# Attention logits from split factors, with one logits tile and one pooling slab, in a strided 3x3 outlook-attention kernel

## What was changed

- The logits' weights are split once, in the statistics phase, into `wah` (rounded to float32r by ScalarE) and `wal` (the rest, by GpSimd). The room for them comes from three other tiles.
- `pool_out` writes the scaled sums to `sums`, a second activation on ScalarE copies them to `ph` as float32r, and a new VectorE subtraction, `pooled_lo`, writes the rest to `pl`. It runs in step t for column t+4, between `x_lo` and `softmax_in`.
- `logits` runs 12 float32r matmuls of 324 columns in place of 4 plain float32 ones.
- `tl` has one buffer in place of two: `softmax_in` of a column waits for the store of the probabilities of the column before. `slab` has one buffer in place of two; its sum goes to the two-deep `sums`.
- The temporaries of the statistics lie in other tiles, and the first two loads of x wait until the statistics are stored.

```diff
-        wa = sb("wa", [P, 2, NA])
+        wah = sb("wah", [P, 2, NA], F32R)
+        wal = sb("wal", [P, 2, NA], F32R)
...
-        tl = sb("tl", [P, 2, NA])
+        tl = sb("tl", [P, NA])
...
-        slab = sb("slab", [P, 2, 2, 2 * C])
+        slab = sb("slab", [P, 2, 2 * C])
+        sums = sb("sums", [P, 2, C])
...
-        pooled = sb("pooled", [P, 2, 2, P])
+        ph = sb("ph", [P, 2, 2, P], F32R)
+        pl = sb("pl", [P, 2, 2, P], F32R)
...
+            sp.wait_ge(s_std, 32)
             load_x(0)
             load_x(1)
-            sp.wait_ge(s_std, 32)
...
+            pool.wait_ge(s_wah, 1)
+            nc.gpsimd.tensor_tensor(wal[:], wat, wah[:].bitcast(F32), ALU.subtract).then_inc(s_wal, 1)
...
             def load_slab(t):
-                k, b = ring(t, 2), image(t)
-                wait(pool, s_um, lin(t, 1, -1))
+                b = image(t)
+                wait(pool, s_pa, lin(t, 2))
...
-                pool.dma_start(slab[:, k], src).then_inc(s_sl[k], 16)
+                pool.dma_start(slab[:], src).then_inc(s_sl, 16)
 
             def sum_slab(t):
                 k = ring(t, 2)
-                wait(pool, s_sl[k], pairs(t, 16, 16))
-                nc.gpsimd.tensor_tensor(slab[:, k, 0], slab[:, k, 0], slab[:, k, 1], ALU.add).then_inc(s_pa, 1)
+                wait(pool, s_sl, lin(t, 16, 16))
+                nc.gpsimd.tensor_tensor(slab[:, 0], slab[:, 0], slab[:, 1], ALU.add).then_inc(s_pa, 1)
+                wait(pool, s_pl, lin(t, 1, -1))
                 wait(pool, s_pa, lin(t, 2, 1))
-                nc.gpsimd.tensor_tensor(slab[:, k, 0, 0:C], slab[:, k, 0, 0:C], slab[:, k, 0, C:2 * C],
-                                        ALU.add).then_inc(s_pa, 1)
+                nc.gpsimd.tensor_tensor(sums[:, k], slab[:, 0, 0:C], slab[:, 0, C:2 * C], ALU.add).then_inc(s_pa, 1)
...
             def logits(t):
                 k = ring(t, 2)
-                wait(pe, s_pu, lin(t, 1, 1))
+                wait(pe, s_pl, lin(t, 1, 1))
                 wait(pe, s_sm, lin(t, SM, 1 - SM))
                 for n in range(2):
-                    for a in range(2):
-                        last = nc.tensor.matmul(psl[:, n, 0:NA // 2], pooled[:, k, a],
-                                                wa[:, a, n * (NA // 2):(n + 1) * (NA // 2)],
-                                                start=(a == 0), stop=(a == 1))
+                    terms = [(p_part, w_part, a) for a in range(2)
+                             for p_part, w_part in ((pl, wah), (ph, wal), (ph, wah))]
+                    for m, (p_part, w_part, a) in enumerate(terms):
+                        last = nc.tensor.matmul(psl[:, n, 0:NA // 2], p_part[:, k, a],
+                                                w_part[:, a, n * (NA // 2):(n + 1) * (NA // 2)],
+                                                start=(m == 0), stop=(m == len(terms) - 1))
                 last.then_inc(s_l, 1)
...
+            act.wait_ge(s_w3, 16)
+            nc.scalar.activation(wah[:], wat, ACT.Copy).then_inc(s_wah, 1)
...
                 for a in range(2):
-                    last = nc.scalar.activation(pooled[:, k, a], psx[:, a * P:(a + 1) * P], ACT.Identity,
+                    last = nc.scalar.activation(sums[:, k, a * P:(a + 1) * P], psx[:, a * P:(a + 1) * P], ACT.Identity,
                                                 scale=pscale[:, b, a:a + 1], bias=pbias[:, b, a:a + 1])
                 last.then_inc(s_pu, 1)
+                wait(act, s_pu, lin(t, 1, 1))
+                nc.scalar.activation(ph[:, k], sums[:, k].rearrange("p (a i) -> p a i", a=2), ACT.Copy).then_inc(s_ph, 1)
...
+            def pooled_lo(t):
+                k = ring(t, 2)
+                wait(dve, s_ph, lin(t, 1, 1))
+                nc.vector.tensor_tensor(pl[:, k], sums[:, k].rearrange("p (a i) -> p a i", a=2), ph[:, k].bitcast(F32),
+                                        ALU.subtract).then_inc(s_pl, 1)
+
             def softmax_in(t):
                 k = ring(t, 2)
-                lg = tl[:, k].rearrange("p (q f) -> p q f", q=Q)
+                lg = tl[:].rearrange("p (q f) -> p q f", q=Q)
                 wait(dve, s_l, lin(t, 1, 1))
-                wait(dve, s_as, lin(t, 16, -16))
...
+                wait(dve, s_as, lin(t, 16))
...
                 if present(t + 3):
                     x_lo(t + 3)
+                if present(t + 4):
+                    pooled_lo(t + 4)
+                if present(t + 3):
                     softmax_in(t + 3)
```

More of the change, by code:

```diff
@@ L32 @@
 KJ_AT = (1, 2, 0)
-W_DMAS = 6
+W_DMAS = 5
 ZEROED = 7
@@ L142, in build @@
             "p (a i j c) -> p a i j c", a=2, i=3, j=3)
+        wat = y3[:].rearrange("p k a j r -> p (k a j r)")[:, 0:2 * NA].rearrange("p (a f) -> p a f", a=2)
         avgm = half[:].rearrange("p q f -> p (q f)")[:, 0:P]
-        slabf = slab[:].rearrange("p k e f -> p (k e f)")
+        slabf = slab[:].rearrange("p e f -> p (e f)")
+        sumsf = sums[:].rearrange("p k c -> p (k c)")
         resf = res[:].rearrange("p k h f -> p (k h f)")
+        nb = STAT_TILES * 6
         bn = [f.rearrange("p (t k) -> p t k", k=6) for f in
[L147 to L151, removed]
+              (resf[:, n * nb:(n + 1) * nb] if n < 21 else slabf[:, (n - 21) * nb:(n - 20) * nb] if n < 31 else
+               sumsf[:, 0:nb] for n in range(GROUPS))]
+        mv = sumsf[:, nb:nb + 2 * GROUPS].rearrange("p (g k) -> p g k", k=2)
+        dev, vpart, gstd, mpart = (sumsf[:, nb + n * GROUPS:nb + (n + 1) * GROUPS] for n in range(2, 6))
         NS = B * (C + 1)
-        tlf = tl[:].rearrange("p k f -> p (k f)")
-        mean_c, rstd_c = (tlf[:, n * NS:(n + 1) * NS].rearrange("p (b c) -> p b c", b=B) for n in range(2))
+        xrf = xraw[:].rearrange("p k a r c -> p (k a r c)")
+        mean_c, rstd_c = (xrf[:, n * NS:(n + 1) * NS].rearrange("p (b c) -> p b c", b=B) for n in range(2))
         psv = ps("psv", [P, 2, 512])
@@ L168, in build @@
         s_wl = sem("s_conv_weights_lo")
+        s_w3 = sem("s_logit_weights")
+        s_wah = sem("s_logit_weights_hi")
+        s_wal = sem("s_logit_weights_lo")
         s_zero = sem("s_zeroed")
@@ L186, in build @@
         s_vg = [sem("s_vg0"), sem("s_vg1")]
-        s_sl = [sem("s_slab_loaded0"), sem("s_slab_loaded1")]
+        s_sl = sem("s_slab_loaded")
         s_pa = sem("s_slab_summed")
@@ L190, in build @@
         s_pu = sem("s_pooled_evacuated")
+        s_ph = sem("s_pooled_hi")
+        s_pl = sem("s_pooled_lo")
         s_l = sem("s_logits")
@@ L250, in _ @@
             stat_tiles(0)
-            sp.dma_start(wa[:], attn_wt.rearrange("(a p) f -> p a f", p=P)).then_inc(s_w, 16)
+            sp.dma_start(wat, attn_wt.rearrange("(a p) f -> p a f", p=P)).then_inc(s_w3, 16)
             sp.dma_start(wp[:], proj_wt.rearrange("(a p) o -> p a o", p=P)).then_inc(s_w, 16)
@@ L274, in store_probs @@
                 dst = bass.AP(scr.tensor, ring(t, 3) * SCR + NA, [[NA, P], [1, NA]])
-                sp.dma_start(dst, tl[:, k]).then_inc(s_as, 16)
+                sp.dma_start(dst, tl[:]).then_inc(s_as, 16)
             def load_probs(t):
@@ L319, in _ @@
         def _(pool):
-            nc.gpsimd.memset(tlf[:, 0:2 * NS], 0.0).then_inc(s_zero, 1)
-            nc.gpsimd.memset(y3[:], 0.0).then_inc(s_zero, 1)
+            nc.gpsimd.memset(xrf[:, 0:2 * NS], 0.0).then_inc(s_zero, 1)
             nc.gpsimd.memset(vzero[:], 0.0).then_inc(s_zero, 1)
@@ L327, in _ @@
             nc.gpsimd.memset(vtok[:, 0, 0:Q:3], 0.0).then_inc(s_zero, 1)
+            pool.wait_ge(s_wah, 1)
+            nc.gpsimd.tensor_tensor(wal[:], wat, wah[:].bitcast(F32), ALU.subtract).then_inc(s_wal, 1)
+            pool.wait_ge(s_wal, 1)
+            nc.gpsimd.memset(y3[:], 0.0).then_inc(s_zero, 1)
             pool.wait_ge(s_st, STAT_DONE)
@@ L487, in transpose_slab @@
                 for a in range(2):
-                    last = nc.tensor.transpose(psx[:, a * P:(a + 1) * P], slab[:, k, 0, a * P:(a + 1) * P], ident[:])
+                    last = nc.tensor.transpose(psx[:, a * P:(a + 1) * P], sums[:, k, a * P:(a + 1) * P], ident[:])
                 last.then_inc(s_um, 1)
@@ L573, in exp @@
                 wait(act, s_sm, lin(t, SM, 6))
-                nc.scalar.activation(tl[:, k], tl[:, k], ACT.Exp, scale=SCALE).then_inc(s_exp, 1)
+                nc.scalar.activation(tl[:], tl[:], ACT.Exp, scale=SCALE).then_inc(s_exp, 1)
             def pool_out(t):
@@ L668, in x_lo @@
                                         ALU.subtract).then_inc(s_lo, 1)
+            def pooled_lo(t):
[3 more added lines that the diff above has]
+                                        ALU.subtract).then_inc(s_pl, 1)
             def softmax_in(t):
                 k = ring(t, 2)
-                lg = tl[:, k].rearrange("p (q f) -> p q f", q=Q)
+                lg = tl[:].rearrange("p (q f) -> p q f", q=Q)
                 wait(dve, s_l, lin(t, 1, 1))
-                wait(dve, s_as, lin(t, 16, -16))
```

(5 more changed lines are left out.)

## The computation

```python
h, w = 128, 128                                   # x is [2, 256, 256, 256], NHWC; K = 3, stride 2, 8 heads of 32
xn = group_norm(x, groups=32)                     # over all positions of an image, no scale or shift
pooled = mean of xn over 2x2 blocks               # [B, 128*128, 256]
a = pooled @ attn_w.T + attn_b                    # the logits, 648 per position
a = softmax(a.reshape(B, h*w, 8, 9, 9) * 32**-0.5, axis=-1)
v = unfold(xn, 3x3, pad 1, stride 2)              # nine taps
v = einsum('blpi,poi->blpo', v, conv_w as [9, 256, 256])
o = einsum('bnlpq,bnlqd->bnlpd', a, v)            # per position and head, 9x9 by 9x32
y = fold(o, 3x3, pad 1, stride 2) @ proj_w.T + proj_b
return x + y
```

## The kernel as it stood

| | before |
|---|---|
| time, median of 3 runs | 4873.31 us |
| the profiled execution: its time | 4870.0 us |
| the profiled execution: its span | 4868.4 us |
| granted TensorE clock, mean | 0.997 |
| PE busy | 4375.4 us (90%) |
| DVE busy | 3705.2 us (76%) |
| ACT busy | 1592.5 us (33%) |
| POOL busy | 2272.9 us (47%) |
| DMA | 1180.41 MB, mean 242 GB/s |

### Its profile

How to read it: one execution, slowest core, us unless ns; L and a number is a source line. 1 busy time by engine, 2 the same in 40 slices (tenths; PEclk the granted TensorE clock), 3 DMA queues, 4 the chain that set the end, 5 groups by cost and what they waited for, 6 DMA issues and landing times.

```text
span 4868.4 us, 149590 instructions
## 1 busy us (share of the span) xinstructions
PE 4375.4 (90%) x56848; PEld 3614.2 (74%) x56848; DVE 3705.2 (76%) x6996; ACT 1592.5 (33%) x3334; POOL 2272.9 (47%) x1807
## 2 busy tenths in 40 slices
PE   0002999999999999999999999999999999999998
PEld 0001888888887888888888888888888888888886
DVE  7988677777777777777777877777777777777775
ACT  0001333333333333333333333333333333333332
POOL 0001455545544555555555555555544555555553
PEclk9999999999999999999999999999999999999999
DMA  9795888888888888888888888888888888888886
GB/s 360 310 358 183 227 238 239 240 239 241 236 239 228 237 238 237 240 238 239 241 236 238 233 240 239 238 239 240 235 239 234 238 239 238 241 238 239 236 239 172
DMA packets 1000849, 1180.41 MB, mean 242 GB/s; under 512 B 416581, under 2 KB 863945, under 8 KB 995785
## 3 DMA queue, kind: packets, MB, share of 16 engines
q1 hardware_dynamic: 715400, 607.59, 42.5%
q0 software_dynamic: 110656, 402.70, 25.0%
q10 hardware_dynamic: 174080, 160.50, 15.1%
HBM read 627.02 MB, written 220.18 MB: 174 GB/s over the span
## 4 chain that ended last, share of the span: by engine, by line
PE 83%; DMA 6%; DVE 6%; issue 2%; SPq 2%; ACT 0%; DVEq 0%; POOL 0%; ACTq 0%
PE psv L426 31%; PE psc L468 21%; PE psp L479 18%; PE psl L452 12%; DMA agvg<-in_x 4%; DMA agvg<-vtok 2%; SPq L231 2%; DVE res L617 2%; PE psx L488 1%; DVE slab L617 1%; DVE slab L624 1%; DVE half L692 1%; DVE agvg L653 0%; DVE tl L686 0%; DVEq L617 0%
## 5 line engine op out<-in xcount | busy, mean ns | idle before, releaser
L426 PE MATMUL psv<-wvh,xl 128*128 128x256 f32 (+1 forms) x3072 | 1222.9, 398 | 6.5 <-ACT vtok L562 4.2
L468 PE MATMUL psc<-agvg 126*32 126x78 f32 x40960 | 1153.6, 251 | 20.2 <-DMA agvg<-vtok 14.0
L468 PEld LDWEIGHTS psc<-agvg 126*32 126x32 f32 x40960 | 971.3, 112 | 191.1 <-issue 144.7
L369 POOL TENSOR_TENSOR res<-res,pb 128x1024 f32<-128x1024 f32 (+1 forms) x256 | 614.9, 2402 | 1039.8 <-DVE res L726 1022.1
L426 PE MATMUL psv<-wvl,xh 128*128 128x256 f32 (+1 forms) x3072 | 1037.9, 338 | 0.0
L426 PE MATMUL psv<-wvh,xh 128*128 128x256 f32 (+1 forms) x3072 | 1036.3, 337 | 0.0
L479 PE MATMUL psp<-wp,y 128*128 128x256 f32 x4096 | 994.2, 385 | 2.1 <-DVE res L726 2.1
L479 PEld LDWEIGHTS psp<-wp,y 128*128 128x128 f32 x4096 | 755.8, 189 | 149.4 <-issue 45.2
L566 ACT ACTIVATE vtok<-psv,vscale 128x256 f32<-128x256 f32 x768 | 363.9, 474 | 1237.8 <-PE psv L426 1237.6
L562 ACT ACTIVATE vtok<-psv,vscale 128x256 f32<-128x256 f32 x768 | 339.3, 476 | 1286.3 <-issue 887.8
L717 DVE TENSOR_TENSOR y<-psc,y 128x156 f32<-128x156 f32 x1016 | 296.5, 292 | 504.2 <-PE psc L468 493.7
(11 more groups left out here) (70 smaller groups left out, 3975.2 us busy)
## 6 DMA issues: line engine op xcount, KB each, us to landing
agvg<-in_x SPq DMA_DIRECT2D x32, 4096.0 KB, 12.5
slab<-in_x POOLq DMA_DIRECT2D x256, 512.0 KB, 6.3
xraw<-in_x SPq DMA_DIRECT2D x512, 256.0 KB, 5.0
res<-in_x POOLq DMA_DIRECT2D x254, 512.0 KB, 7.2
out_y<-res POOLq DMA_DIRECT2D x254, 512.0 KB, 4.2
agvg<-vtok ACTq DMA_DIRECT2D x1024, 126.0 KB
agvg<-vtok SPq DMA_DIRECT2D x1024, 126.0 KB
scr_probs<-tl SPq DMA_DIRECT2D x256, 324.0 KB
```

What stands on the lines that cost most here:

```text
L369: nc.gpsimd.tensor_tensor(tile, tile, pb[:].unsqueeze(1).unsqueeze(1).broadcast_to([P, 2, n, C]), ALU.add).then_inc(s_rb, 1)
L426: last = nc.tensor.matmul(psv[:, bank, at * C:(at + n) * C], x_part[:, k, 2 * a + row, first:first + P], w_part[:, a, ki, kj].rearrange("p ...
L468: last = nc.tensor.matmul(psc[part, s % 2, n // 4, 3 * GR * (g - g0):3 * GR * (g - g0 + 1)], vg[0:KP, k, g, n * HD:(n + 1) * HD], probs[:, n],
```

## Expected

TensorE was taken to set the pace at 17.1 us per column. From 4873 us, 125 us of saving came off and 7 us were added (5 for waits on v's moves, 2 for the start): 4755 us, range 4735 to 4805.

## On the chip

The edit cost 3.8% of the run time.

| | before | after |
|---|---|---|
| time, median | 4873.85 us (4 runs) | 5058.88 us (4 runs) |
| ratio, 95% interval | | 1.0377 [1.0359, 1.0395], slower |
| span of the profiled execution | 4868.4 us | 5055.3 us |
| granted TensorE clock, mean | 0.997 | 0.996 |
| PE busy | 4375.4 us | 4316.2 us |

What follows compares the result with a forecast made beforehand.

Steps and rivals of the forecast that it cites:

- TensorE sets the pace, so what it saves per column is saved in the kernel.: Main stretch: a column takes TensorE 17.1 us; what it saves per column is saved nearly in full, 256 times.
- VectorE gets one subtraction of about 0.45 us where it waits 0.75 us today.: VectorE: a subtraction of 256 elements ahead of the bias addition, where it waits 0.75 us for the logits.
- The saving: TensorE's logits: eight passes of 2.28 us become twelve products of 1.79 us, saving 0.49 us per column, 125 us in all.
- The single logits tile: Bias addition waits for the previous probabilities' store, which may take 7.7 us to land before lengthening a 16.6 us period.
- The fear of this ring: Store, addition, exp and normalisation become 17.4 us if the store takes 8.5 us or more; kernel about 4960 us.
- this way: Strongest way to the other side: late probabilities' store, about 4960 us; slower by over 0.2% had chance 0.06.
- 5 us for waits on v's moves: SyncE still issues for 15 us of every column and DMA engines get busier, so some 5 us are added.

## Afterwards

### Why the prediction was wrong

The prediction was 4755 us, range 4735 to 4805, with 0.91 for faster; the kernel took 5059 us, 3.8% more than before.

- **Main cause.** The new subtraction `pooled_lo` was put into a closed ring, a chain of waits through GpSimd and VectorE that comes back to its start one column later: bias_res (GpSimd adds the projection's bias to res), the store of res, its landing, GpSimd's next load, less_mean (GpSimd subtracts the mean from x), the slab's first sum, x_lo (VectorE forms the rest of x), pooled_lo, softmax_in (VectorE's addition of the logits' bias and the maximum), res_add (VectorE adds the projection to res), bias_res again. Before, this ring had 1.7 us of slack in one column looked at, and about 0.9 us in the median column. The subtraction took 0.8 us, and the store of res landed 1.1 us later (from its issue to the next load's issue 4.81 us in the median before, 5.94 us after). Together they closed the slack: 17.94 us in a column of the trace after against TensorE's 17.04 us before.
- **What shows it.** With the subtraction moved behind res_add the kernel took 4894 us, with it left out 4888 us: 165 and 171 us of the 185 us lost. With GpSimd's less_mean cut to 32 elements it took 4858 us, and with 0.59 us more work per column in TensorE's logits 5050 us, no more than without. In 203 of 236 columns of the kernel after (600 to 4800 us), x_lo ended 1.09 us behind GpSimd's first slab sum, whether it had started 2.7 us behind less_mean or 0.57 us ahead of it, so there it is GpSimd that ends it; in 31 other columns x_lo started earlier still and ran free.
- **What that leaves.** Without the subtraction in the ring the kernel was still 133 to 139 us above the forecast. Of the 304 us between forecast and measurement, cutting less_mean gave 201 us, cutting bias_res too gave 68 us more (4790 us), and of the last 35 us the saving put too high is 25 us.
- **"TensorE sets the pace, so what it saves per column is saved in the kernel."** True of the kernel before (11 us of waits in 4200). The inference failed: a ring of nearly the same length lay beneath it. It was legible in the trace before: only 0.9 us between the end of GpSimd's first slab sum and the start of x_lo, and 0.75 us ahead of the addition of the logits' bias.
- **"VectorE gets one subtraction of about 0.45 us where it waits 0.75 us today."** This is the step that failed. The 0.75 us were read as room, though the wait was TensorE's pace showing through and would shrink with the faster logits; and the subtraction, 0.42 us alone, took 1.16 us in the mean where it stood. Nothing was priced for x_lo either, whose mean went from 1.52 to 3.69 us, 557 of VectorE's 773 us more; that stretch by itself is not the loss, as x_lo still took 3.40 us in the kernel of 4894 us. x_lo and pooled_lo both read two tiles from SBUF, and stood still while GpSimd read SBUF. The trace before showed that already in the softmax, where the sum of 288 elements took 2.49 us in the mean, under bias_res, and the maximum of the same size 0.46 us. The operations with one input in PSUM did not stall: the projection's addition took 0.69 us inside less_mean's 1.98 us. The Trainium skill, "SBUF — State Buffer", section "Who interferes with whom", says that a VectorE instruction with two SBUF inputs contends with a GpSimd instruction that reads SBUF, and one with at most one SBUF input does not; these numbers agree.
- **The saving: 0.49 us per column forecast, 0.39 us measured** (2.28 us of passes to 1.89 us), 100 us in place of 125. The products follow one another at 0.148 us as forecast; the first takes 0.25 us to the second. With both of GpSimd's large operations (less_mean and bias_res) cut to 32 elements the kernel took 4790 us, 83 us below before.
- **The single logits tile.** The prediction let the probabilities' store land in up to 7.7 us before the single tile would cost anything. Right: VectorE waited 1.0 us in all for that store from 600 to 5000 us, and the single tiles alone cost nothing that can be measured (4878 us). The fear of this ring was well placed, but for other orders of work: with less_mean and the sums moved ahead of the load of res the softmax ended late, the store's landings (5.3 and 7.9 us in the columns looked at) came onto the path, and the kernel took 5279 us. That the change would end slower was foreseen only by this way, which was not the one that came.
- **5 us for waits on v's moves.** TensorE waited for them for 74 us between 600 and 4800 us after, against 5 us before. With less_mean cut it was 62 us, with bias_res cut too 15 us (to 4700 us). That part of it comes from the late softmax, and so the late store and move, fits these numbers and was not tested by itself.

What stays open: why the store of res lands later. GpSimd's wait for it went from 4.0 to 5.1 us per column (982.5 us in 245.7 columns, 1204.3 us in 235.1). In the columns looked at, ScalarE's move of v was issued 0.5 us after that store before (4.0 us from the store to the next load) and 0.8 us ahead of it after (6.0 us), and with less_mean cut 0.1 us after it (5.3 us). That fits queueing behind v's move, but no run isolated it.

### What to carry to other kernels

A saturated engine hides every ring that is a little shorter than its own period: before pricing a saving, walk the second-longest closed chain (here GpSimd, a store's landing, VectorE) and compare it with the new period, and price added work by whether it stands in that chain. Overlaps between VectorE instructions with two SBUF inputs and GpSimd instructions are to be looked for in the trace before, since a shift of phase by a microsecond creates them; the stretched instruction shows up as a mean far above that of an equal one elsewhere. When a stall is moved by reordering, ask which chain receives it: here the softmax in front of a single tile was a worse place than x_lo.

### What the runs showed of the hardware that was not expected

- In one column of the kernel after, x_lo (VectorE's subtraction with two SBUF inputs) was recorded as starting 0.20 us before GpSimd's less_mean (2510.26 and 2510.46) and ended at 2514.78, 1.1 us after GpSimd's less_mean and first slab sum, while less_mean took its usual 1.99 us. The same held in every column of the kernel after in which x_lo started up to 0.57 us ahead. GpSimd's issue of a DMA (2509.72 to 2510.44) was the instruction under way when x_lo started. In the 31 columns in which x_lo started 0.65 us or more ahead of less_mean, at most 0.10 us into that issue, it took 1.22 us. The Trainium skill, "SBUF — State Buffer", section "SBUF: two separate sides", says that whichever of the two starts first gets the shared port pair for its whole instruction; in that column the recorded starts would give the hold to x_lo, and the durations give it to GpSimd.
- In another place the records agree with that page of the Trainium skill. With less_mean cut, a VectorE sum recorded 0.01 us before bias_res took its plain 0.46 us while bias_res took 2.70 us in place of 2.38 us, and the next VectorE operation stalled for 2.39 us.
- The stall falls on GpSimd too: its second slab sum, 0.73 us alone, took 1.61 us where it met x_lo and pooled_lo.
- The landing of the probabilities' store, 324 KB, took 2.3 to 9.0 us, with a median of 6.0 us, between 600 and 4800 us of the kernel with less_mean and the sums moved ahead of the load of res.
